# The query computed and split first, its feature forms made from it by a 0/1 matrix in two products instead of three

## The chip, the cores and the metric

The kernel runs on all 8 cores of one Trainium2 chip, one sequence of 512 tokens per core, without communication between cores. The metric is the device time in microseconds of the slowest core. A core has TensorE (matrix products, PE in the profile), VectorE (DVE), ScalarE (ACT), GpSimd (POOL) and SyncE (SP, which issues DMAs).

## The reference

The input x is 8 sequences of 512 tokens with 128 numbers each. The block is a "macaron": half a feed-forward, an attention, half a feed-forward, each added to x, each on a normalized x. The feed-forward is a mixture of 8 experts (128 to 512 to 128), of which the two with the highest router value count for a token. The attention is linear, with a second-order Taylor feature map:

```python
def second_taylor_expansion(x):          # x: one head's 16 numbers
    x2 = einsum('...i,...j->...ij', x, x) * 0.5 ** 0.5
    return concatenate([ones, x, x2.reshape(256)], axis=-1)

normed = rms_norm(x, gamma)
q, k, v = heads(normed @ w_q), heads_of_two(normed @ w_kv)   # 8 heads of 16
q = second_taylor_expansion(q * 16 ** -0.5)
k = second_taylor_expansion(k)
kv_state = einsum('bhnd,bhne->bhde', k, v)
den = einsum('bhnd,bhd->bhn', q, sum(k, over tokens))
out = einsum('bhnd,bhde->bhne', q, kv_state) / maximum(den, EPS)
return out @ w_out

x = x + 0.5 * ffn(layernorm(x)); x = x + attn(layernorm(x)); x = x + 0.5 * ffn(layernorm(x))
```

## The kernel before, in words

**Precision.** Products run in the fp32r type. Each operand is kept as a rounded high part and a low part, the residue; a product is then three products accumulated in PSUM: high x high, high x low, low x high (`three`, lines 767 to 770). ScalarE writes the high parts (a copy that rounds), and VectorE or GpSimd subtracts to get the low ones.

**Query features.** A product of two numbers a*b is had from squares: (a+b)^2, a^2 and b^2, with the key's side arranged to match. So the kernel needs, for each token, sums q_i + q_j of a head's query and the q_i themselves. They are linear in the normalized x, so before the change they are 10 *forms* (`QCH`), each 128 rows of (token-wise) x times a 128x128 weight matrix `wu[:, j, :]`. `wu` is built while the first feed-forward runs: ScalarE scales w_q by gamma and 16^-0.5 into several places (`scale_weights`, line 642, units 8 to 15), GpSimd adds pairs of columns (`join_weights`, line 527, units 18 to 21), ScalarE rounds `wu` to `wu_h` (`round_weights`, line 660, units 22 and 23), GpSimd subtracts to get `wu_l` (`attention_lo`, line 541, units 24 and 25).

**Halves.** The tokens go in two halves of 256 (g = 0, 1). `query_forms(g, p)` (line 953) makes a pair of forms: 2 x 3 products of 256 columns into one of two PSUM banks of `z`. ScalarE squares the pair into `phq` (`square`, line 684). A pair may go into its bank when the pair before the last has been squared (`q_squared`).

**Keys and values.** `keys_values(g)` multiplies by the key and value weights (line 935). For half 1 it works on the raw x (`transpose_raw`, `raw_hi`, `raw_lo`), and ScalarE applies rstd while it copies (`copy_kv`, line 669). VectorE and GpSimd make the key features (`key_features`, `key_pairs`), `sum_keys` sums them into a state in PSUM bank `N`, VectorE copies this (`kvs`), `transpose_kv` turns it, and `place_kvA` (ScalarE) and `place_kvB` (VectorE) place it. `heads_den(g)` (banks `DEN` and `Q`) and `heads_out(g)` (bank `N`) multiply it by `phq`. VectorE floors and inverts the denominators and divides; `project(g)` applies w_out.

**Order.** Each engine's program is written out by hand and runs strictly in its order; semaphores join them. The two feed-forwards are loops over units (`ffn`), in which TensorE's second product lags the first by three units. What the change touches stands between the two loops: on TensorE lines 1096 to 1125, on ScalarE 745 to 763, on VectorE 1431 to 1456. The order on TensorE before:

```python
ffn(FFN1); transpose_sum(1); query_forms(0, 0); transpose_raw(); query_forms(0, 1); query_forms(0, 2)
keys_values(1); ...; sum_keys(0); sum_keys(1); query_forms(0, 3); sum_keys(HC); sum_keys(HC + 1)
transpose_xn(LN_ATTN + 1); query_forms(0, 4); transpose_kv(); query_forms(1, 0); heads_den(0); heads_out(0)
query_forms(1, 1); ...; project(0); query_forms(1, 2..4); transpose_xn(LN2); keep_busy(3); ...; ffn(FFN2)
```

`heads_den(1)`, `heads_out(1)` and `project(1)` stand inside the second feed-forward's first units.

Of the kernel before, what the change touches and what calls it, by code (L numbers as in the profile page):

```python
# [160 lines left out]

SCALE_UNITS, JOIN_UNITS, ROUND_UNITS, LO_UNITS = (8, 9, 10, 11, 12, 14, 15), (18, 20, 21), (20, 22, 23), (24, 25)
PROJECT_UNIT = {1: 1, 2: 2, 3: 5, 4: 9, 5: 11, 6: 13, 7: 15}
# [19 lines left out]
def macaron(nc, x_d, gamma_d, wq_d, wkv_d, wo_d, gw_d, gb_d, w1_d, b1_d, w2_d, b2_d, out_d):  # L183
    with ExitStack() as ctx:
# [21 lines left out]
        gam, gam_q = sb("gam", [P, 1]), sb("gam_q", [P, 1])  # L206
        wu_h, wu_l = sb("wu_h", [P, QCH, P], F32R), sb("wu_l", [P, QCH, P], F32R)
        wkv_h, wkv_l = sb("wkv_h", [P, KVW], F32R), sb("wkv_l", [P, KVW], F32R)
# [41 lines left out]
        def place(where, *shape):  # L250
# [9 lines left out]
        wq = place("phq", HEADS, DH).rearrange("p (h i) -> p h i", h=HEADS)  # L260
        wq_w = place("phq", HEADS, KW).rearrange("p (h i) -> p h i", h=HEADS)
        wkv, wkv_f = place("phq", 2 * D), place("phq", KVW)
        kvs = place("stage", HG, FF).rearrange("p (k f) -> p k f", k=HG)
# [38 lines left out]
            [sem(f"w_hi{n}") for n in range(PARTS)], [sem(f"w_lo{n}") for n in range(PARTS)], sem("gw_split"))  # L302
        gam_ready, attn_scaled, wu_zeroed, wu_joined, wk_step, attn_rounded, wkv_ready, wu_ready = (
            sem(n) for n in
            ("gam_ready", "attn_scaled", "wu_zeroed", "wu_joined", "wk_step", "attn_rounded", "wkv_ready", "wu_ready"))
        z_done, h_hi, h_lo = sem("z_done"), sem("h_hi"), sem("h_lo")
# [36 lines left out]
        RES1, RES_ATTN, RES2 = 0, NH, 2 * NH  # L343
        POOL_HEADS = (HEADS, 3)

        def half(g):
# [120 lines left out]
        def _(pool):  # L467
# [72 lines left out]

            def attention_lo(step):
                part = slice(step * QCH // 2, (step + 1) * QCH // 2)
                pool.wait_ge(attn_rounded, step + 2)
                pool.tensor_tensor(wu_l[:, part, :], wu[:, part, :], wu_h[:, part, :].bitcast(F32),
                                   ALU.subtract).then_inc(wu_ready, 1)

# [7 lines left out]
            def ffn(f):  # L554
                for u in range(UNITS + LAG + 2):
                    if f == FFN1:
                        for n in range(PARTS):
                            if POOL_LO.get(n) == u:
                                split_part(n)
                        if u == 3:  # L560
                            constants()
                        if u in JOIN_UNITS:
                            join_weights(JOIN_UNITS.index(u))
                        if u in LO_UNITS:
                            attention_lo(LO_UNITS.index(u))
# [24 lines left out]
        def _(act):  # L590
# [51 lines left out]
            def scale_weights(step):  # L642


                act.wait_ge(attn_loaded, 3 * 16)
                act.wait_ge(gam_ready, 1)
                k_in = wkv[:, 0:D].rearrange("p (h i) -> p h i", h=HEADS)
                k_out = wkv_f[:, 0:C_T].rearrange("p (h i) -> p h i", h=HEADS)
                wuA = wu[:, 0:HEADS, :].rearrange("p h (d i) -> p h d i", d=ND)
                wuB = wu[:, HEADS:QCH, :].rearrange("p k (j f) -> p (k j) f", f=QUAD)  # L650
                if step == 6:
                    act.wait_ge(wu_zeroed, 1)
                out, src, by = (
                    (k_out[:, :, 0:DH], k_in, gam), (k_out[:, :, DH:KW], k_in[:, :, 0:ND], gam),
                    (wkv_f[:, C_V:KVW], wkv[:, D:2 * D], gam),
                    (wq_w[:, :, 0:DH], wq, gam_q), (wq_w[:, :, DH:KW], wq[:, :, 0:ND], gam_q),
                    (wuA[:, :, 0, :], wq, gam_q), (wuB[:, :, FB_LIN:FB_ONE], wq, gam_q))[step]
                act.activation(out, src, ACT.Copy, scale=by[:, 0:1]).then_inc(attn_scaled, 1)

            def round_weights(step):  # L660
                if step == 0:
                    act.wait_ge(wkv_centred, 1)
                    act.activation(wkv_h[:, :], M[:, 0:KVW], ACT.Copy).then_inc(attn_rounded, 1)
                else:
                    part = slice((step - 1) * QCH // 2, step * QCH // 2)
                    act.wait_ge(wu_joined, len(JOIN_UNITS))
                    act.activation(wu_h[:, part, :], wu[:, part, :], ACT.Copy).then_inc(attn_rounded, 1)

# [8 lines left out]
            def place_kv(t):  # L677
# [3 lines left out]
                act.activation(phk[:, t, :, FA + FB_LIN:FA + FB_ONE], kw[:, t, :, 0:DH], ACT.Copy)  # L681
                act.activation(phk[:, t, :, FA + FB_ONE], ksum[:, t, :], ACT.Copy, scale=-1.0, bias=2.0).then_inc(v_copied, 1)

            def square(g, p):
# [59 lines left out]
            round_xT(LN1)  # L744
            ffn(FFN1)
            square(0, 0)
            act.wait_ge(raw_full, 1)
# [9 lines left out]
            place_kvA()  # L757
            square(0, 4)
            for p in range(QCH // 2 - 1):
                square(1, p)  # L760
# [5 lines left out]
        def _(pe):  # L766
# [168 lines left out]
            def keys_values(g):  # L935
# [10 lines left out]
                for c in range(HC):  # L946
# [4 lines left out]
                    pe.matmul(KV_c[c], t_lo[:, tok[c]], wkv_h[:, :], start=False, stop=True).then_inc(kv_full, 1)  # L951

            def query_forms(g, p):

                n = g * QCH // 2 + p
                if p == 0:
                    xT_ready(LN_ATTN + g)
                if n < 2:
                    pe.wait_ge(h_lo, UNITS)
                    pe.wait_ge(wu_ready, 2)  # L960
                else:
                    pe.wait_ge(q_squared, n - 1)
                for a in range(2):
                    j = 2 * p + a
                    mm = three(z[:, n % 2, a, :], wu_h[:, j, :], wu_l[:, j, :], nTh[:, half(g)], nTl[:, half(g)],
                               True, True)
                mm.then_inc(q_full, 1)
# [127 lines left out]
            keep_busy(3)  # L1095
            ffn(FFN1)
            transpose_sum(1)
            query_forms(0, 0)
# [31 lines left out]
        def _(dve):  # L1130
# [163 lines left out]
            def place_kvB():  # L1294
# [148 lines left out]
            split_xT(LN_ATTN + 1)  # L1443
            place_kvB()
            invert_den(0)
            invert_den(1)
# [40 lines left out]
```

## Time and profile before

| what | value |
|---|---|
| median of 3 runs | 148.79 us (148.75 to 164.47) |
| the profiled execution | 148.6 us, span 146.9 us (slowest of 8 cores, 145.7 to 146.9) |
| TensorE busy | 138.9 us, 95% of the span |
| VectorE busy | 98.5 us, 67% |
| ScalarE busy | 69.7 us, 47% |
| GpSimd busy | 47.9 us, 33% |
| TensorE's share of the chain that ended last | 74% (VectorE 8%, GpSimd 2%, ScalarE 2%, issue 12%) |

The span goes from the first to the last instruction of a core. The matrix products are pipelined: a row's duration is the latency of the instruction, and the distance between two starts is what one costs. The first feed-forward's last products start at 67.78 us and the second's first at 88.83 us. In rows of the timeline a bracket gives the time for which the engine stood idle before the row, and what released it.

### The profile page before, as it was taken

The page shows a single profiled execution, that of the slowest core. Times are in us where ns is not written, and L with a number is a line of the kernel's source. Part 1 is how long each engine was busy: PE and PEld are TensorE (multiplying, and loading weights), DVE is VectorE, ACT ScalarE, POOL GpSimd, SP SyncE. Part 2 cuts the span into 40 slices and gives each one's busy share as a digit, 9 for nine tenths or more (in the row PEclk, how much of TensorE's full clock was granted, in tenths as well). Part 3 has the DMA queues.
Part 4 walks back from the last instruction along what each step waited for, and adds up shares of the span by engine and source line. Part 5 has one row for each costly group of instructions (what it writes and reads, how often), then busy time and mean ns, then how long its engine had stood idle before and what let it go on. Part 6 is the DMA issues. An engine that isn't in the chain of part 4 may idle for free.

```text
span 146.9 us, 2886 instructions; the slowest of 8 cores (145.7 to 146.9 us)
## 1 busy us (share of the span) xinstructions
PE 138.9 (95%) x1052; PEld 119.3 (81%) x1052; DVE 98.5 (67%) x253; ACT 69.7 (47%) x140; POOL 47.9 (33%) x73
## 2 busy tenths in 40 slices
PE   6999999999999999699979989999799999999992
PEld 6787977777789999698847578689699998888992
DVE  2648896575876766944594754997689747566562
ACT  3037658776754753344755044363343544344410
POOL 7406223346296393316750010000322024032030
PEclk9999999999999999999999999999999999999999
DMA  3669995184012442110000000001100037400602
GB/s 115 56 201 211 252 289 185 36 180 34 4 40 11 36 63 51 25 36 0 0 4 0 4 0 0 7 2 26 46 4 0 2 72 129 91 15 21 36 0 71
DMA packets 10119, 8.65 MB, mean 59 GB/s; under 512 B 1458, under 2 KB 8306, under 8 KB 10106
## 3 DMA queue, kind: packets, MB, share of 16 engines
q1 hardware_dynamic: 9962, 8.22, 27.3%
q10 hardware_dynamic: 144, 0.26, 0.6%
q8 instruction: 8, 0.13, 0.4%
q14 instruction: 5, 0.04, 0.1%
HBM read 8.16 MB, written 0.29 MB: 58 GB/s over the span
## 4 chain that ended last, share of the span: by engine, by line
PE 74%; issue 12%; DVE 8%; POOL 2%; ACT 2%; DVEq 0%; POOLq 0%; ACTq 0%
PE z L789 6%; PE z L794 6%; PE z L790 6%; PE y L770 6%; PE y L769 6%; PE y L768 6%; PE N L768 3%; PE y L1087 3%; PE N L770 3%; PE N L769 3%; PE DEN L794 3%; PE DEN L789 3%; PE DEN L790 3%; PE Q L900 3%; POOL rstd L470 2%
## 5 line engine op out<-in xcount | busy, mean ns | idle before, releaser
L594 ACT ACTIVATE hh<-z 128x512 fp32r<-128x512 f32 x46 | 27.5, 598 | 34.7 <-PE z L794 34.4
L1136 DVE SCALAR_TENSOR_TENSOR hl<-z,hh 128x512 fp32r<-128x512 f32 x46 | 31.6, 688 | 18.0 <-ACT hh L594 17.5
L524 POOL TENSOR_TENSOR acc<-acc,gy 128x256 f32<-128x256 f32 (+1 forms) x18 | 16.7, 930 | 42.7 <-DVE gy L1160 42.7
L768 PE MATMUL y<-hh,w2h 128*128 128x256 f32 (+1 forms) x72 | 24.3, 337 | 0.0
L789 PE MATMUL z<-xTh,w1h 128*128 128x256 f32 (+1 forms) x76 | 22.4, 313 | 0.3 <-DVE w1l L1267 0.3
L769 PE MATMUL y<-hl,w2h 128*128 128x256 f32 (+1 forms) x72 | 21.9, 304 | 0.0
L770 PE MATMUL y<-hh,w2l 128*128 128x256 f32 (+1 forms) x72 | 21.9, 304 | 0.0
L790 PE MATMUL z<-xTh,w1l 128*128 128x256 f32 (+1 forms) x76 | 21.6, 303 | 0.0
L794 PE MATMUL z<-xTl,w1h 128*128 128x256 f32 (+1 forms) x76 | 18.1, 303 | 0.0
L1136 DVE SCALAR_TENSOR_TENSOR hl<-DEN,hh 128x512 fp32r<-128x512 f32 x18 | 12.4, 690 | 7.8 <-ACT hh L594 7.6
L594 ACT ACTIVATE hh<-DEN 128x512 fp32r<-128x512 f32 x18 | 10.8, 598 | 11.5 <-PE DEN L794 11.3
L789 PEld LDWEIGHTS z<-xTh,w1h 128*128 128x128 f32 x76 | 14.3, 188 | 1.9 <-issue 0.6
L516 POOL TENSOR_TENSOR w2l<-stage,w2h 128x512 fp32r<-128x512 f32 x8 | 10.3, 1293 | 16.4 <-ACT w2h L640 16.4
L470 POOL TENSOR_TENSOR rstd<-var,mhalf 128x2 f32<-128x2 f32 x6 | 4.4, 726 | 32.7 <-DVE var L1186 28.3
L768 PEld LDWEIGHTS y<-hh,w2h 128*128 128x128 f32 x72 | 13.5, 188 | 1.8 <-issue 0.7
L769 PEld LDWEIGHTS y<-hl,w2h 128*128 128x128 f32 x72 | 13.6, 189 | 1.7 <-issue 1.2
L790 PEld LDWEIGHTS z<-xTh,w1l 128*128 128x128 f32 x76 | 14.3, 189 | 0.7
L770 PEld LDWEIGHTS y<-hh,w2l 128*128 128x128 f32 x72 | 13.5, 188 | 0.7
L794 PEld LDWEIGHTS z<-xTl,w1h 128*128 128x128 f32 x76 | 12.1, 189 | 0.7
L768 PE MATMUL N<-hh,w2h 128*128 128x256 f32 (+1 forms) x32 | 10.8, 336 | 0.0
L769 PE MATMUL N<-hl,w2h 128*128 128x256 f32 (+1 forms) x32 | 9.8, 307 | 0.0
L770 PE MATMUL N<-hh,w2l 128*128 128x256 f32 (+1 forms) x32 | 9.8, 307 | 0.0
(226 smaller groups left out, 283.9 us busy)
## 6 DMA issues: line engine op xcount, KB each, us to landing
stage<-in_w SPq DMA_DIRECT2D x15, 256.0 KB, 6.2
gate<-gates_dr SPq DMA_DIRECT2D x14, 128.0 KB, 4.6
gate<-gates_dr SPq DMA_DIRECT2D x6, 256.0 KB, 5.6
stage<-in_w ACTq DMA_DIRECT2D x1, 256.0 KB, 3.5
x<-in_x SPq DMA_DIRECT2D x2, 128.0 KB, 3.6
out<-x SPq DMA_DIRECT2D x2, 128.0 KB, 1.7
phq<-in_wkv SPq DMA_DIRECT2D x1, 128.0 KB, 6.2
phq<-in_wq SPq DMA_DIRECT2D x1, 64.0 KB, 6.6
```

What stands on the lines that cost most here:

```text
L470: pool.tensor_tensor(rstd[:, chunks(o % NH)], var[:, chunks(o % NH)], mhalf[:, :], ALU.pow).then_inc(rstd_ready, 1)
L516: pool.tensor_tensor(part_lo[n][rows], stage[rows, n, :], part_hi[n][rows].bitcast(F32), ALU.subtract).then_inc(w_lo[n], 1)
L524: pool.tensor_tensor(acc[:, tokens(q)], acc[:, tokens(q)], gy[:, q % 2, 0:width(q)], ALU.add).then_inc(acc_done, 1)
L594: act.activation(hh[:, v % RING, :], z_of(v), ACT.Relu).then_inc(h_hi, 1)
L768: pe.matmul(out, a_hi, b_hi, start=start, stop=False)
L769: pe.matmul(out, a_hi, b_lo, start=False, stop=False)
L770: return pe.matmul(out, a_lo, b_hi, start=False, stop=stop)
L789: pe.matmul(out[:, cc * w:(cc + 1) * w], w1h[:, e, col], x_hi, start=(cc == 0), stop=False)
L790: pe.matmul(out[:, cc * w:(cc + 1) * w], w1l[:, e, col], x_hi, start=False, stop=False)
L794: mm = pe.matmul(out[:, cc * w:(cc + 1) * w], w1h[:, e, col], x_lo, start=False, stop=(cc == len(cols) - 1))
L900: mm = pe.matmul(projected(e), less_last[:, :], stage[:, 2 * e, :], start=True, stop=(e >= COLUMN_EXPERTS))
L1136: dve.scalar_tensor_tensor(hl[:, v % RING, :], z_of(v), 0.0, hh[:, v % RING, :].bitcast(F32), ALU.max, ALU.subtract).then_inc(h_lo, 1)
```

## The change

The scaled w_q (`wq_s`) is now itself split into `wq_h` and `wq_l`. TensorE first computes the query of a half from it (`queries(g)`, three products of 256 columns, into the first half of PSUM bank `DEN` for g = 0 and `N` for g = 1). ScalarE rounds it (`round_query`), VectorE subtracts (`split_query`). The matrix `wu` now holds sums of columns of the identity, so only zeros and ones; its rounded copy `forms_of` has no residue. A form is then two products: `forms_of` times the query's high part and times its low part. `queries(0)` stands before `transpose_sum(1)`, `queries(1)` behind `transpose_kv()`, and the pair (1, 0) moves behind `heads_out(0)`, the pair (1, 1) behind `project(0)`.

```diff
-SCALE_UNITS, JOIN_UNITS, ROUND_UNITS, LO_UNITS = (8, 9, 10, 11, 12, 14, 15), (18, 20, 21), (20, 22, 23), (24, 25)
+SCALE_UNITS, JOIN_UNITS, ROUND_UNITS, LO_UNITS = (8, 9, 10, 11, 12, 14, 15, 16), (18, 20, 21), (20, 22, 23, 24), (25,)
...
-        wu_h, wu_l = sb("wu_h", [P, QCH, P], F32R), sb("wu_l", [P, QCH, P], F32R)
+        forms_of = sb("forms_of", [P, QCH, P], F32R)
+        wq_h, wq_l = sb("wq_h", [P, P], F32R), sb("wq_l", [P, P], F32R)
+        qh, ql = sb("qh", [P, T], F32R), sb("ql", [P, T], F32R)
...
+        def query_bank(g):
+            return (DEN, N)[g][:, 0:TH]
...
-            def attention_lo(step):
-                part = slice(step * QCH // 2, (step + 1) * QCH // 2)
-                pool.wait_ge(attn_rounded, step + 2)
-                pool.tensor_tensor(wu_l[:, part, :], wu[:, part, :], wu_h[:, part, :].bitcast(F32),
-                                   ALU.subtract).then_inc(wu_ready, 1)
+            def attention_lo():
+                pool.wait_ge(attn_rounded, 4)
+                pool.tensor_tensor(wq_l[:, :], wq_s, wq_h[:, :].bitcast(F32), ALU.subtract).then_inc(wq_ready, 1)
...
+                one = ident[:, :].rearrange("p (h i) -> p h i", h=HEADS)
...
-                    (wq_w[:, :, 0:DH], wq, gam_q), (wq_w[:, :, DH:KW], wq[:, :, 0:ND], gam_q),
-                    (wuA[:, :, 0, :], wq, gam_q), (wuB[:, :, FB_LIN:FB_ONE], wq, gam_q))[step]
+                    (wq_w[:, :, 0:DH], one, 1.0), (wq_w[:, :, DH:KW], one[:, :, 0:ND], 1.0),
+                    (wuA[:, :, 0, :], one, 1.0), (wuB[:, :, FB_LIN:FB_ONE], one, 1.0),
+                    (wq_s, wq.rearrange("p h i -> p (h i)"), gam_q[:, 0:1]))[step]
...
+                else:
+                    act.wait_ge(attn_scaled, len(SCALE_UNITS))
+                    act.activation(wq_h[:, :], wq_s, ACT.Copy).then_inc(attn_rounded, 1)
...
+            def round_query(g):
+                act.wait_ge(query_full, g + 1)
+                act.activation(qh[:, half(g)], query_bank(g), ACT.Copy).then_inc(query_hi, 1)
...
             ffn(FFN1)
+            round_query(0)
             square(0, 0)
...
             square(0, 4)
+            round_query(1)
             for p in range(QCH // 2 - 1):
                 square(1, p)
...
+            def queries(g):
+
+                xT_ready(LN_ATTN + g)
+                if g == 0:
+                    pe.wait_ge(h_lo, UNITS)
+                    pe.wait_ge(wq_ready, 1)
+                else:
+                    pe.wait_ge(kvs_ready, 1)
+                three(query_bank(g), wq_h[:, :], wq_l[:, :], nTh[:, half(g)], nTl[:, half(g)], True, True).then_inc(query_full, 1)
+
             def query_forms(g, p):
 
                 n = g * QCH // 2 + p
                 if p == 0:
-                    xT_ready(LN_ATTN + g)
+                    pe.wait_ge(query_hi, g + 1)
+                    pe.wait_ge(query_lo, g + 1)
                 if n < 2:
                     pe.wait_ge(h_lo, UNITS)
-                    pe.wait_ge(wu_ready, 2)
...
-                    mm = three(z[:, n % 2, a, :], wu_h[:, j, :], wu_l[:, j, :], nTh[:, half(g)], nTl[:, half(g)],
-                               True, True)
+                    pe.matmul(z[:, n % 2, a, :], forms_of[:, j, :], qh[:, half(g)], start=True, stop=False)
+                    mm = pe.matmul(z[:, n % 2, a, :], forms_of[:, j, :], ql[:, half(g)], start=False, stop=True)
...
             ffn(FFN1)
+            queries(0)
             transpose_sum(1)
...
             transpose_kv()
+            queries(1)
+            heads_den(0)
+            pe.wait_ge(query_lo, NH)
+            heads_out(0)
             query_forms(1, 0)
-            heads_den(0)
-            heads_out(0)
-            query_forms(1, 1)
             pe.wait_ge(wo_loaded, 16)
             project(0)
-            for p in range(2, QCH // 2):
+            for p in range(1, QCH // 2):
                 query_forms(1, p)
...
+            def split_query(g):
+                dve.wait_ge(query_hi, g + 1)
+                dve.tensor_tensor(ql[:, half(g)], query_bank(g), qh[:, half(g)].bitcast(F32), ALU.subtract).then_inc(query_lo, 1)
...
             ffn(FFN1)
+            split_query(0)
             add_ffn(RES1 + 1, 1)
...
             place_kvB()
+            split_query(1)
             invert_den(0)
```

## Rows read from the trace of the kernel before

**Rows 1.** Head of the page: the span.
```profile
span 146.9 us, 2886 instructions; the slowest of 8 cores (145.7 to 146.9 us)
```

**Rows 2.** Busy time by stretch: us of each engine and instructions, granted clock (PEclk), DMA.
```profile
67.90:88.80 20.90, 19.10 (x234) 15.01 (x233) 12.72 (x39) 9.13 (x23) 7.38 (x7) 1.00 0.01 2
...
74.00:78.00 4.00, 2.95 (x50) 2.02 (x43) 3.65 (x9) 1.63 (x8) 1.70 (x2) 1.00 0.00 0
```

**Rows 3.** Timeline of TensorE around the first forms: start, duration, line, operation, tiles.
```profile
67.78 0.28 PE L770 MATMUL y<-hh,w2l 128*128 128x256 f32 x1
...
68.24 0.68 PE L830 MATMUL M<-ident,acc 128*128 128x128 f32 x4 [0.18 <-POOL acc L524]
...
68.76 0.61 PE L834 MATMUL M<-ident,gy 128*128 128x128 f32 x4
...
69.13 0.36 PE L768 MATMUL z<-nTh,wu_h 128*128 128x256 f32 x1
...
69.33 0.28 PE L769 MATMUL z<-nTl,wu_h 128*128 128x256 f32 x1
...
69.80 0.28 PE L770 MATMUL z<-nTh,wu_l 128*128 128x256 f32 x1
```

**Rows 4.** Timelines of VectorE, ScalarE and GpSimd in the same stretch.
```profile
68.10 0.48 DVE L1160 SCALAR_TENSOR_TENSOR gy<-y,b2c,gate 128x256 f32<-128x256 f32 x1 [0.59 <-PE y L770]
...
69.41 0.42 DVE L1272 SCALAR_TENSOR_TENSOR x<-M,x 128x256 f32<-128x256 f32 x1 [0.83 <-PE M L834]
...
70.12 0.60 ACT L688 ACTIVATE phq<-z 128x512 f32<-128x512 f32 x1 [2.48 <-PE z L770]
...
70.61 0.38 ACT L748 ACTIVATE xTh<-M 128x256 fp32r<-128x256 f32 x1
...
71.10 0.42 DVE L1435 TENSOR_TENSOR xTl<-M,xTh 128x256 fp32r<-128x256 f32 x1 [0.46 <-ACT xTh L748]
...
71.96 0.82 POOL L470 TENSOR_TENSOR rstd<-var,mhalf 128x2 f32<-128x2 f32 x1 [0.30 <-DVE var L1183]
```

**Rows 5.** Timeline of TensorE from the key features to the second feed-forward.
```profile
75.90 0.75 PE L977 MATMUL N<-stage,vp 128*32 128x160 f32 x16 [0.81 <-DVE stage L1291]
...
78.56 0.38 PE L985 MATMUL DEN<-ident,stage 128*128 128x128 f32 x2
...
79.13 0.38 PE L768 MATMUL z<-nTh,wu_h 128*128 128x256 f32 x1
...
80.01 0.64 PE L1000 MATMUL DEN<-phq,stage 128*32 128x128 f32 x16
...
82.89 0.65 PE L1006 MATMUL N<-phq,stage 128*64 128x256 f32 x4
...
84.28 0.60 PE L1028 MATMUL M<-wo,stage 128*128 128x128 f32 x4
...
87.82 0.44 PE L850 MATMUL M<-ident,xn 128*128 128x128 f32 x2 [0.57 <-DVE xn L1195]
```

**Rows 6.** Timelines of VectorE and ScalarE in the same stretch.
```profile
77.71 0.49 DVE L1442 COPY stage<-N 128x320 f32<-128x320 f32 x1 [0.35 <-PE N L977]
...
78.46 0.42 DVE L1203 TENSOR_TENSOR nTl<-M,nTh 128x256 fp32r<-128x256 f32 x1 [0.26 <-ACT nTh L612]
...
79.04 0.45 ACT L697 ACTIVATE stage<-DEN 128x128 f32<-128x128 f32 x2 [0.60 <-PE DEN L985]
...
79.37 0.69 ACT L688 ACTIVATE phq<-z,bias 128x512 f32<-128x512 f32 x1
...
81.07 0.29 DVE L1307 TENSOR_SCALAR stage<-DEN 128x128 f32<-128x128 f32 x1 [1.24 <-PE DEN L1006]
...
83.59 0.42 DVE L1315 TENSOR_TENSOR stage<-N,stage 128x256 f32<-128x256 f32 x1
```

**Rows 7.** Timelines of ScalarE and GpSimd: a scaling and the wide residues.
```profile
38.55 0.39 ACT L658 ACTIVATE phq<-phq,gam_q 128x128 f32<-128x128 f32 x1
...
51.79 3.12 POOL L544 TENSOR_TENSOR wu_l<-phq,wu_h 128x640 fp32r<-128x640 f32 x2
```

More of the change, by code:

```diff
@@ L261, in macaron @@
         wq_w = place("phq", HEADS, KW).rearrange("p (h i) -> p h i", h=HEADS)
+        wq_s = place("phq", D)
         wkv, wkv_f = place("phq", 2 * D), place("phq", KVW)
@@ L302, in macaron @@
             [sem(f"w_hi{n}") for n in range(PARTS)], [sem(f"w_lo{n}") for n in range(PARTS)], sem("gw_split"))
-        gam_ready, attn_scaled, wu_zeroed, wu_joined, wk_step, attn_rounded, wkv_ready, wu_ready = (
+        gam_ready, attn_scaled, wu_zeroed, wu_joined, wk_step, attn_rounded, wkv_ready, wq_ready = (
             sem(n) for n in
-            ("gam_ready", "attn_scaled", "wu_zeroed", "wu_joined", "wk_step", "attn_rounded", "wkv_ready", "wu_ready"))
+            ("gam_ready", "attn_scaled", "wu_zeroed", "wu_joined", "wk_step", "attn_rounded", "wkv_ready", "wq_ready"))
+        query_full, query_hi, query_lo = sem("query_full"), sem("query_hi"), sem("query_lo")
         z_done, h_hi, h_lo = sem("z_done"), sem("h_hi"), sem("h_lo")
@@ L564, in ffn @@
                         if u in LO_UNITS:
-                            attention_lo(LO_UNITS.index(u))
+                            attention_lo()
                         if u == 29:
@@ L652, in scale_weights @@
                     act.wait_ge(wu_zeroed, 1)
+                one = ident[:, :].rearrange("p (h i) -> p h i", h=HEADS)
                 out, src, by = (
-                    (k_out[:, :, 0:DH], k_in, gam), (k_out[:, :, DH:KW], k_in[:, :, 0:ND], gam),
-                    (wkv_f[:, C_V:KVW], wkv[:, D:2 * D], gam),
-                    (wq_w[:, :, 0:DH], wq, gam_q), (wq_w[:, :, DH:KW], wq[:, :, 0:ND], gam_q),
-                    (wuA[:, :, 0, :], wq, gam_q), (wuB[:, :, FB_LIN:FB_ONE], wq, gam_q))[step]
-                act.activation(out, src, ACT.Copy, scale=by[:, 0:1]).then_inc(attn_scaled, 1)
+                    (k_out[:, :, 0:DH], k_in, gam[:, 0:1]), (k_out[:, :, DH:KW], k_in[:, :, 0:ND], gam[:, 0:1]),
+                    (wkv_f[:, C_V:KVW], wkv[:, D:2 * D], gam[:, 0:1]),
+                    (wq_w[:, :, 0:DH], one, 1.0), (wq_w[:, :, DH:KW], one[:, :, 0:ND], 1.0),
+                    (wuA[:, :, 0, :], one, 1.0), (wuB[:, :, FB_LIN:FB_ONE], one, 1.0),
+                    (wq_s, wq.rearrange("p h i -> p (h i)"), gam_q[:, 0:1]))[step]
+                act.activation(out, src, ACT.Copy, scale=by).then_inc(attn_scaled, 1)
             def round_weights(step):
@@ L663, in round_weights @@
                     act.activation(wkv_h[:, :], M[:, 0:KVW], ACT.Copy).then_inc(attn_rounded, 1)
-                else:
+                elif step < 3:
                     part = slice((step - 1) * QCH // 2, step * QCH // 2)
                     act.wait_ge(wu_joined, len(JOIN_UNITS))
-                    act.activation(wu_h[:, part, :], wu[:, part, :], ACT.Copy).then_inc(attn_rounded, 1)
+                    act.activation(forms_of[:, part, :], wu[:, part, :], ACT.Copy).then_inc(attn_rounded, 1)
+                else:
+                    act.wait_ge(attn_scaled, len(SCALE_UNITS))
+                    act.activation(wq_h[:, :], wq_s, ACT.Copy).then_inc(attn_rounded, 1)
             def copy_kv(g, c):
```

## The prediction, made blind

> **What bounds the kernel now.** I read the busy shares first, then the chain of waits, then the stretch between the two feed-forward halves instruction by instruction. The span is 146.9 us [rows 1]. The profiled execution took 148.6 us, so 1.7 us lie around the span; the runs shown have a median of 148.79 us, 0.19 us above it. I make the sum against 148.6 and add the 0.19 at the end. 2% of the time, 3.0 us, is about what a measurement of this kernel can tell from no change.
>
> The diff touches three places: weight preparation beside the first feed-forward, and the two attention stages between the feed-forwards. The attention stretch, 67.90 to 88.80 us, is 20.9 us long and TensorE is busy in 19.10 of it [rows 2]. That looks like a TensorE bound, and it is not one throughout: the reader is to see rows whose start is set by TensorE's own order, and rows whose start is set by ScalarE, VectorE or GpSimd. In the first part, up to about 77.6 us, the path runs from the first pair of query forms through their square (70.12), the rounding of the raw x behind it (70.61), its residue (71.10), the rstd of half 1 (71.96) and then through the key features; TensorE waits 0.81 us for these at 75.90 [rows 3, 4, 5]. From 78.56 to 84.28 us it is TensorE's order [rows 5]. From 84.28 to 87.82 it is latency again: projection, residual, statistics, rstd, normalized x, transpose, and TensorE's next step waits 0.57 us [rows 5].
>
> **What the change removes and adds.** A query product with 256 columns takes one slot: from 69.33 to 69.80 there are four, 0.1175 us each [rows 3]. (The 0.28 us of one row are its latency.) The first one behind transposes takes 0.20 (69.13 to 69.33) [rows 3]. Before, 10 forms x 3 products x 2 halves = 60 products. After, 10 x 2 x 2 = 40, and 3 for the query of each half = 46. So 14 slots go, 14 x 0.1175 = 1.64 us, seven in each half. This is the most that TensorE can give back; the question is how much lies on the path. All 8 cores run dense products here. The row says a slot of 0.1175 us at a granted clock of 1.00 of 2.4 GHz [rows 2, 3]. The Trainium skill (TensorE: Matmul & The Clock Gate, "Part 1: The HAM clock gate") says to budget 1.95 GHz for sustained dense work on all cores, by which a slot would be some 0.13 us, the 14 slots 1.84 us and the sum below -0.6 instead of -0.5, an estimate. The trace does not agree: its slots are shorter.
>
> *Beside the first feed-forward.* ScalarE gets one more scaling (nearest row 0.39 us [rows 7]) and one more rounding of 128x128 (0.39 as well). TensorE is fed by ScalarE through a ring with a lag of three units, and both additions fall in units where neither transposes nor routing wait. GpSimd loses both residues of the wide matrix, 3.12 us [rows 7], and gets one of 128x128, about a tenth of the columns. None of it is waited for before 67.9 us. The cover is TensorE's own work; without it the cost would be 0.8 us, with it I take 0. Both ends: -0.1 (GpSimd less in the way) to +0.4 (half of the scaling work seen).
>
> *Half 0, up to the first square.* TensorE finishes the feed-forward's last product slot at about 67.90 (67.78 + 0.12) and then waits for the accumulator, until 68.24 [rows 3]. The three query products fit in this hole: 67.90, 68.02, 68.13, next slot 68.25. Cost to the transposes of the sum: 0.01 us. The query is complete at 68.13 + 0.28 = 68.41. ScalarE is idle (2.48 us before 70.12 [rows 4]) and starts some 0.04 later, as it does at 70.12 behind the last form product (69.80 + 0.28 = 70.08 [rows 3, 4]); a 256-column rounding takes 0.38 (70.61) [rows 4], so it ends at 68.83. VectorE has its last gating until 68.58 (68.10 + 0.48) and starts 0.03 to 0.11 behind ScalarE (71.10 against 70.61 + 0.38 is 0.11) [rows 4]; a 256-column split is 0.42, so it ends between 69.28 and 69.36. The add that is queued behind it on VectorE starts at 69.41 [rows 4], so it just fits. The forms started at 69.13; now they start at 69.33 to 69.42, since TensorE has nothing else ahead of them. Four products instead of six: the last ends at start + 0.20 + 2 x 0.1175 + 0.28, that is 70.05 to 70.14, where it was 70.08. So the square at 70.12 moves by -0.03 to +0.06; **I take +0.05**. The chain behind it goes along one to one. The hand-off swallows what the two products gave. Bounds: 0.0 and +0.35, the latter if the three products sit in front of the transposes in full.
>
> *Half 0, the other four pairs.* They lose 8 slots, 0.94 us, and all of it is cover: rstd comes from VectorE and GpSimd, the key features from VectorE. TensorE's wait at 75.90 only gets longer, from 0.81 to about 1.0 us. Gain 0, for the first three pairs. The last pair (0,4) stands behind the transposes of x at 77.6, two slots shorter: the transposes of the key-value state need the copy of it, which is ready at 77.71 + 0.49 = 78.20 [rows 6]. They started at 78.56 and now at 78.56 - 0.235 = 78.33. Gain 0.23.
>
> *Half 1.* Then comes the query of half 1. It needs nTl, ready at 78.46 + 0.42 = 78.88 [rows 6], plus 0.06 to TensorE: 78.95. TensorE's own order would permit 79.13 - 0.23 = 78.90 [rows 5], so 0.05 is lost. The denominators started at 80.01, behind six products from 79.13; three products from 78.95 put them at 80.01 - 0.18 - 0.35 = 79.48. Their operands are ready: the state's transposes move 0.23 earlier, so ScalarE's two placements (79.04) end near 79.26, its square of pair (0,4) (79.37, 0.69) near 79.83 [rows 6]. The second part of the first denominator begins 0.57 in, at 80.05, and finds it. The first denominator ends at about 80.51 (before: ready for VectorE at 81.07 [rows 6], less 0.53 = 80.54). Now the added work: ScalarE's rounding of the query stands behind the square, 79.83 to 80.16; VectorE's split waits for it, 80.22 to 80.68 at the latest, and the floor of the denominator is queued behind the split. So it starts at 80.70 rather than 80.54: gain 0.37 instead of 0.53. The numerators overwrite the query's bank and wait for the split too, but TensorE gets there at about 81.4 only. VectorE takes 2.52 us from the first floor to the division (81.07 to 83.59 [rows 6]), thus 83.22, and the numerators end at 82.89 + 0.65 - 0.51 = 83.03 [rows 5], so VectorE sets it. Quotient at 83.64, TensorE at 83.70. Form pair (1,0) fills the time between (four slots from about 82.96, to 83.51). Before, the quotient was ready at 84.01 but the projection had to wait for the six products of pair (1,1), until 84.28 [rows 5, 6]. **Gain 84.28 - 83.70 = 0.58 us.** Bounds: 0.3 (ScalarE's rounding and the split some 0.3 later) and 0.75.
>
> *Behind the projection.* Four pairs are now behind it instead of three, 16 products instead of 18. Two banks are shared with the squares (0.60 us each [rows 4]): by that alternation I get the fourth pair issued by 86.7 us, and the transposes of the normalized x come at 87.82 - 0.58 = 87.24 [rows 5]. 0.5 us of cover; the whole 0.58 goes through. ScalarE's fourth square ends near 86.9, before its rounding of that x. From 88.8 on the second feed-forward only starts earlier.
>
> **Sum:** 0 + 0.05 + 0 - 0.58 = -0.53 us. 148.6 - 0.5 = 148.1 for a profiled execution, 148.79 - 0.5 = **148.3 us** as a median.
>
> **Rivals.**
> *A, the forecast:* most of the removed products are cover, 0.5 us come from the half-1 order. 147.9 to 148.6. Chance 0.62.
> *B, slower: the hand-off takes the place of the products.* Place: the query's way ScalarE, VectorE, TensorE before pair (0,0). Price: each 0.1 us by which the split ends behind 69.36 puts the square, and with VectorE's add behind the split also the raw x, 0.1 us later. With the upper bound of +0.35, the +0.3 beside the feed-forward and half 1 reduced to -0.3: +0.35, 149.1 us. It decides when the split ends behind about 69.9. For it: a margin of only 0.05 us at 69.41. Against it: TensorE's hole of 0.34 us and idle ScalarE. Chance 0.14.
> *C, no change:* half 1 gains 0.58 and it is taken back, because pairs (1,1) to (1,4) with their squares arrive behind 87.24, or the split holds the reciprocals. 148.7 to 148.8. Against: 0.5 us of cover. Chance 0.14.
> *D, all slots count:* -1.64 us, 147.1. Against: the 0.81 us wait at 75.90 shows that half 0 isn't TensorE's. A middle is 147.5. Chance 0.07.
> *E, the clock:* TensorE is busy in 2.95 of the 4.00 us from 74 to 78, with a granted clock of 1.00 [rows 2], and the change thins exactly this stretch by four slots. If the clock fell to its lower level, 1.2 GHz, there, the 5.7 us of TensorE's order from 78.56 to 84.28 [rows 5] would double: +5.7 - 0.5, 154 us. Against: the added idle time is 0.2 us in one place. Chance 0.03. This is the rule of the Trainium skill (TensorE: Matmul & The Clock Gate, "Part 1: The HAM clock gate") that speaks against the change: activity keeps the full rate up, and half rate is what an idle engine falls back to. No row here shows the fall inside the stretch.
>
> **Numbers.** The range is 147.5 to 149.1: it takes in A, C, nearly all of B and the middle of D, and leaves out E and the rest of D. Faster by over 2% (under 145.8) lies beyond the 1.64 us, 0.02 for what I don't see; slower by over 2% is E, 0.03; within 2%: 0.95.
>
> **What the changed profile would show.** (1) Query products in the hole behind the last feed-forward product, transposes of the sum as early as before. (2) The first form of pair (0,0) released by VectorE's split, 0.2 to 0.3 us later than 69.13, its square at 70.1 to 70.2. (3) TensorE's wait for the key features longer than 0.81. (4) Denominators about 0.5 us earlier, the floor right behind the split. (5) The projection at 83.7 to 83.8, released by the quotient. (6) Transposes of the normalized x waiting for VectorE, with pair (1,4) done. Wrong it would be if (2) is later than 70.4, if the floor comes behind 81.0, if step (6) is released by a square, or if the first feed-forward ends at another time than 67.9.

## The result

The changed kernel takes **148.19 us** (median of 7 executions, 148.15 to 148.39) against 148.75 us before. The ratio is 0.9968, 95% interval 0.9956 to 0.9981: 0.5 us faster; the forecast was 148.3 us. (Some executions, of before and of variants, took 164 to 166 us with a lower clock on one die; the ratios leave them out.)

The head of the page and its chain by engine, after:

```profile
span 146.5 us, 2866 instructions; the slowest of 8 cores (145.2 to 146.5 us)
...
PE 138.1 (94%) x1038; PEld 117.9 (80%) x1038; DVE 99.4 (68%) x255; ACT 70.3 (48%) x144; POOL 45.3 (31%) x72
...
PE 75%; issue 12%; DVE 7%; ACT 2%; POOL 2%; DVEq 0%; POOLq 0%; ACTq 0%
```

TensorE is busy 0.8 us less than before. Where the time went is read from the stretch between the feed-forwards. TensorE's timeline in it, slowest core (start, duration; a bracket gives the idle time before it and its releaser):

```profile
67.92 0.28 PE L786 MATMUL y<-hh,w2l 128*128 128x256 f32 x1
68.03 0.28 PE L784 MATMUL DEN<-nTh,wq_h 128*128 128x256 f32 x1
...
68.25 0.28 PE L786 MATMUL DEN<-nTh,wq_l 128*128 128x256 f32 x1
68.43 0.68 PE L846 MATMUL M<-ident,acc 128*128 128x128 f32 x4
...
69.51 0.36 PE L991 MATMUL z<-qh,forms_of 128*128 128x256 f32 x1
...
76.08 0.75 PE L1003 MATMUL N<-stage,vp 128*32 128x160 f32 x16 [1.30 <-DVE stage L1319]
...
78.50 0.38 PE L1011 MATMUL DEN<-ident,stage 128*128 128x128 f32 x2
...
79.17 0.36 PE L784 MATMUL N<-nTh,wq_h 128*128 128x256 f32 x1
...
79.68 0.65 PE L1026 MATMUL DEN<-phq,stage 128*32 128x128 f32 x16
...
83.84 0.68 PE L1054 MATMUL M<-wo,stage 128*128 128x128 f32 x4
...
87.46 0.44 PE L866 MATMUL M<-ident,xn 128*128 128x128 f32 x2 [0.55 <-DVE xn L1223]
```

The first feed-forward ends at 68.03 on this core, where it was 67.90 [rows 3]. The 0.13 us arose before the changed stretch, and cores of one execution differ here by more (66.5 to 68.1), so times are read against it. The query products fill the hole (68.03 to 68.25), the transposes of the sum follow at 68.43, the first form at 69.51. TensorE's wait for the key features is 1.30 us, from 0.81 [rows 5]. The denominators start at 79.68 (80.01), the projection at 83.84 (84.28), the transposes of the normalized x at 87.46 (87.82) [rows 5]. The other engines, after:

```profile
68.57 0.38 ACT L696 ACTIVATE qh<-DEN 128x256 fp32r<-128x256 f32 x1 [0.73 <-PE DEN L786]
...
68.98 0.42 DVE L1333 TENSOR_TENSOR ql<-DEN,qh 128x256 fp32r<-128x256 f32 x1 [0.27 <-ACT qh L696]
...
70.25 0.60 ACT L702 ACTIVATE phq<-z 128x512 f32<-128x512 f32 x1 [1.30 <-PE z L992]
...
71.57 0.29 DVE L1209 TENSOR_SCALAR flat<-mv 128x2 f32<-128x2 f32 x1
...
68.25 3.59 POOL L557 TENSOR_TENSOR stage<-kv 128x896 f32<-128x896 f32 x2
72.14 0.82 POOL L477 TENSOR_TENSOR rstd<-var,mhalf 128x2 f32<-128x2 f32 x1 [0.31 <-DVE var L1211]
...
80.31 0.42 DVE L1333 TENSOR_TENSOR ql<-N,qh 128x256 fp32r<-128x256 f32 x1 [0.54 <-ACT qh L696]
80.74 0.29 DVE L1339 TENSOR_SCALAR stage<-DEN 128x128 f32<-128x128 f32 x1
...
83.27 0.43 DVE L1347 TENSOR_TENSOR stage<-N,stage 128x256 f32<-128x256 f32 x1
```

To tell differences of 0.1 us apart I divided the stretch at the same instructions in every kernel. Each figure is the median over the 8 cores of one profiled execution, in us. *s1* goes from the end of the feed-forward's last slot to the first square (ScalarE), *s2* from there to the rounding of the normalized x of half 1 (78.05 before), *s3* to the first denominator product, *s4* to the projection, and *s5* to the transposes of the normalized x. The runs `e_...` are explained below. Three cores of e_two and one of after ran part of the stretch at a lower clock; the medians hide what that cost them.

```
                   s1     s2     s1+s2   s3     s4     s5    to next feed-forward   ratio to before
before            2.26   7.94   10.19   1.97   4.28   3.54        20.98             1
after             2.24   7.96   10.19   1.47   4.16   3.62        20.44             0.9968
e_order           2.24   7.95   10.18   1.58   4.28   3.54        20.59             0.9975
e_two             1.99   8.17   10.20   1.58   4.16   3.62        20.56             0.9999
e_two_fill        2.00   8.17   10.16   1.57   4.16   3.61        20.52             0.9972
e_two_fill_pool   2.04   7.92    9.95   1.58   4.16   3.61        20.30             0.9957
e_late            2.52   7.84   10.36   1.47   4.30   3.61        20.74             0.9985
e_forms_first     2.24   7.94   10.18   3.26   4.16   3.62        22.21             1.0087
e_dve             2.23   7.45    9.68   1.47   4.16   3.61        19.93             0.9921
```

From the next feed-forward's start to the end of the span it is 58.04 us before and 58.05 after: what is gained between the feed-forwards is kept, and nothing is gained elsewhere.

### The profile page after: what moved, and what is told of

The parts are those of the page before. It is cut to its first block, busy times and chain, and to the rows that moved or that the text cites. A ratio compares the mean times of both kernels' runs of the same rounds, so it can differ in the third digit from the quotient of the medians.

```text
span 146.5 us, 2866 instructions; the slowest of 8 cores (145.2 to 146.5 us)
## 1 busy us (share of the span) xinstructions
PE 138.1 (94%) x1038; PEld 117.9 (80%) x1038; DVE 99.4 (68%) x255; ACT 70.3 (48%) x144; POOL 45.3 (31%) x72
## 4 chain that ended last, share of the span: by engine, by line
PE 75%; issue 12%; DVE 7%; ACT 2%; POOL 2%; DVEq 0%; POOLq 0%; ACTq 0%
PE z L805 6%; PE y L785 6%; PE y L786 6%; PE y L784 6%; PE z L810 6%; PE z L806 6%; PE N L784 4%; PE y L1113 3%; PE N L785 3%; PE N L786 3%; PE Q L916 3%; PE DEN L810 3%; PE DEN L805 3%; PE DEN L806 3%; POOL rstd L477 2%
## 5 line engine op out<-in xcount | busy, mean ns | idle before, releaser
L785 PE MATMUL y<-hl,w2h 128*128 128x256 f32 (+1 forms) x72 | 21.9, 304 | 0.0
L786 PE MATMUL y<-hh,w2l 128*128 128x256 f32 (+1 forms) x72 | 21.9, 304 | 0.0
```

The costliest lines, as they stand in the source:

```text
L785: pe.matmul(out, a_hi, b_lo, start=False, stop=False)
L786: return pe.matmul(out, a_lo, b_hi, start=False, stop=stop)
```

## The experiments

### Which part of the change pays: e_order

```diff
             transpose_kv()
-            query_forms(1, 0)
             heads_den(0)
             heads_out(0)
-            query_forms(1, 1)
+            query_forms(1, 0)
             pe.wait_ge(wo_loaded, 16)
             project(0)
-            for p in range(2, QCH // 2):
+            for p in range(1, QCH // 2):
```

> The kernel before with one thing of the change: on TensorE the denominators and numerators of half 0 stand right behind the turned state, pair (1,0) behind them, pair (1,1) behind the projection. Forms stay at three products, no query is computed. Theory 1 (the order of half 1 is what pays): the denominators start when ScalarE's placement permits it, 79.49 + 0.06 = 79.55 instead of 80.01; the six products of pair (1,0) end behind the numerators at about 83.8, the projection starts at 83.85 instead of 84.28; -0.4 us, i.e. nearly all that the change brought. Rival (the product slots taken off the path pay, the order only makes room for the hand-off): -0.1 us or nothing.

Measured: 148.41 us, ratio 0.9975 (0.9966 to 0.9983), -0.4 us. Three quarters of the gain come from moving two lines of TensorE's order, without any query. TensorE there, core 2:

```profile
79.80 0.65 PE L1000 MATMUL DEN<-phq,stage 128*32 128x128 f32 x16 [0.43 <-ACT stage L697]
...
83.27 0.38 PE L768 MATMUL z<-nTh,wu_h 128*128 128x256 f32 x1
...
84.07 0.60 PE L1028 MATMUL M<-wo,stage 128*128 128x128 f32 x4
```

The denominators now wait 0.43 us for ScalarE's placement. The six products of pair (1,0) put off the projection to 84.07, though VectorE divides at 83.38 and so has the quotient at 83.81. What the query computed first and its two-product forms add shows against this: s3 1.58 to 1.47, s4 4.28 to 4.16, s5 0.08 worse; together 0.15 us in the traces and 0.1 us in the ratios, whose intervals overlap.

### What product slots are worth, and the clock: e_two, e_two_fill, e_fill

e_two is the kernel before with `three(...)` in the forms replaced by its first two products; it leaves out the product with the weights' low part.

> The kernel before with the third product of every form (low part of the weights times high part of x) left out, 20 slots of 0.1175 us fewer, the order and everything else as before. It shows what product slots are worth where they stand. Theory 1: only those of pairs (0,0), (0,4), (1,0), (1,1) lie on the path, two each: 0.24 + 0.24 + 0.24 + 0.2 = -0.9 us, and TensorE's wait at 75.90 grows from 0.8 to about 1.3 us. Rival 'every slot counts': -2.35 us. Rival 'all cover but the half-1 pairs': -0.45 us.

Measured: 148.72 us, ratio 0.9999 (0.9991 to 1.0008). Twenty slots are gone and nothing is gained. 35 of the 88 cores of its 11 executions had a mean granted clock of 0.988, and the slowest core was one of them each time; none of the 200 cores of the executions of before beside it did. Core 0, by stretch (duration, then busy time and instructions of TensorE, its weight loads, VectorE, ScalarE and GpSimd, the granted clock, and the DMA's share and GB/s):

```profile
75.00:76.00 1.00, 0.75 (x16) 0.42 (x16) 1.00 (x4) 0.00 (x0) 0.00 (x0) 1.00 0.06 16
...
78.00:79.00 1.00, 1.00 (x21) 0.60 (x19) 0.29 (x1) 0.21 (x2) 0.00 (x0) 0.50 0.00 0
...
80.00:81.00 1.00, 1.00 (x21) 0.65 (x20) 0.00 (x0) 0.60 (x1) 0.00 (x0) 0.79 0.00 0
```

Its hole ahead of the key sums, on TensorE's timeline, and two form products behind it:

```profile
75.17 0.75 PE L977 MATMUL N<-stage,vp 128*32 128x160 f32 x16 [1.50 <-DVE stage L1291]
...
77.64 0.41 PE L965 MATMUL z<-nTh,wu_h 128*128 128x256 f32 x1
77.85 0.41 PE L966 MATMUL z<-nTl,wu_h 128*128 128x256 f32 x1
```

Behind 1.50 and 0.24 us of idling the granted clock is 0.50, TensorE's 1.2 GHz level; a form product takes 0.21 us there (77.64 to 77.85) instead of 0.1175. The three cores hit in this execution need 21.9 us from the end of the one feed-forward to the start of the next, the five others 20.5 to 20.6. The changed kernel does the same, but seldom: on 3 of 56 cores. Core 4 of its profile:

```profile
75.00:76.00 1.00, 0.76 (x20) 0.39 (x12) 0.99 (x5) 0.00 (x0) 0.00 (x0) 0.81 0.00 0
76.00:77.00 1.00, 1.00 (x14) 0.49 (x7) 0.16 (x1) 0.00 (x0) 0.00 (x0) 0.50 0.00 0
...
79.00:80.00 1.00, 1.00 (x25) 0.79 (x19) 0.49 (x2) 1.00 (x4) 0.00 (x0) 0.98 0.00 0
```

That core needed 8.74 us in s2 where the others needed about 7.96, and 2.10 us in s3 instead of 1.47: 1.4 us more in all. It was still not the slowest of its execution (146.4 us against 146.5). The Trainium skill (TensorE: Matmul & The Clock Gate, "Part 1: The HAM clock gate") says that activity releases the throttle and that an idle engine is found at half rate. The trace agrees as to the direction: the clock fell behind idle time. Two runs put filler products (`keep_busy(6)`, in e_fill `keep_busy(5)`) behind `query_forms(0, 3)`, into the hole:

> The kernel before without the third product of every form, as in the run e_two (148.72 us, where a mean clock of 0.988 stood on 2 to 5 cores of each execution), now with six filler products (12 slots of about 0.11 us) in TensorE's hole ahead of the key sums of half 1. Theory 1 (the time from the last feed-forward product to the next feed-forward was 20.56 us on cores that kept their clock, against 20.98 before, and the clock alone took it back): no core at 0.988, 148.4 us, -0.4 us against before. Rival 'the clock fell for another reason, or is not what costs': 148.7 us again.

Measured: 148.34 us, 0.9972 (0.9962 to 0.9982); none of 64 cores lost its clock. The fillers compute nothing and bring back 0.4 us: the fall of the clock had taken it. On the five cores of e_two that kept their clock, the stretch is as long as in e_two_fill (20.5 to 20.6 us against 20.52). With the clock held, the rival that took all but the half-1 pairs for cover (-0.45 us) is the one that fits.

> The changed kernel with five filler products (ten slots of about 0.11 us) in TensorE's hole ahead of the key sums of half 1, where the profile of the changed kernel shows 1.30 us idle and, on core 4 alone, the granted clock falling to 0.50 right behind the hole, at about 75.6 to 79.0. Theory 1 (the thinner stretch lets the clock fall on some core in some runs, 0.8 us on that core): no core shows a mean clock of 0.988 any more; median of the slowest core 0 to -0.1 us, since the core hit is seldom the slowest. Rival 'the fall has another cause than the hole': 0.988 is still seen on some core. Rival 'the fillers are in the way': +0.1 us or more, key sums later than 76.1.

Measured: 148.31 us, 0.9967 (0.9956 to 0.9978); none of 56 cores. The time is that of the changed kernel. 3 in 56 against none is too few to call the fall ended, and the fall cost the changed kernel nothing that can be measured: its three executions with a fallen core took 148.15 to 148.27, the four without 148.17 to 148.39. The cores hit had spans of 146.4 to 146.5 us. Without the 1.4 us they would have been among the shortest of their executions, at 145.0 to 145.1 us, an estimate, and so the loss mostly stayed hidden behind the other cores. In e_two each execution had 2 to 5 cores hit.

### What holds half 0: e_two_fill_pool, e_late

Even with the clock held, e_two_fill gained 0.4 us, not the 0.9 that I had expected of these twenty slots in e_two: s1 is 0.26 shorter than before, and s1 + s2 only 0.03. From the transposes of the sum (68.24) to rstd (71.96) [rows 3, 4] it is 3.72 us before, 3.71 after and 3.72 in e_two. VectorE and GpSimd of e_two, core 5:

```profile
69.85 0.42 DVE L1435 TENSOR_TENSOR xTl<-M,xTh 128x256 fp32r<-128x256 f32 x1 [0.22 <-ACT xTh L748]
70.20 0.48 DVE L1181 TENSOR_SCALAR flat<-mv 128x2 f32<-128x2 f32 x1
70.71 0.16 DVE L1183 SCALAR_TENSOR_TENSOR var<-mv,flat 128x2 f32<-128x2 f32 x1
...
67.06 3.59 POOL L552 TENSOR_TENSOR stage<-kv 128x896 f32<-128x896 f32 x2
70.95 0.82 POOL L470 TENSOR_TENSOR rstd<-var,mhalf 128x2 f32<-128x2 f32 x1 [0.30 <-DVE var L1183]
```

VectorE's small `flat` (2 columns) runs from 70.20 to 70.68, until GpSimd's key pairs end at 70.65 (67.06 + 3.59), and rstd stands behind these pairs in GpSimd's own order too. The kernel before shows the same, with less time to wait:

```profile
71.44 0.24 DVE L1181 TENSOR_SCALAR flat<-mv 128x2 f32<-128x2 f32 x1
...
68.06 3.59 POOL L552 TENSOR_TENSOR stage<-kv 128x896 f32<-128x896 f32 x2
```

The pairs end at 71.65 and `flat` at 71.68; in the changed kernel it is 71.84 and 71.86. The next run takes three heads of the second chunk from GpSimd (the lines that follow from it are left out):

```diff
-        POOL_HEADS = (HEADS, 3)                      # by half
+        POOL_HEADS = (8, 5, 3, 3)                    # by chunk of 128 tokens; VectorE does the others
```

> The run e_two_fill with three of the eight heads' key pairs of the second chunk of half 0 moved from GpSimd to VectorE, which does them behind the variance, in a time in which it is idle. Theory 2 (in half 0 the rstd of half 1 is held by GpSimd's two key-pair instructions, 3.59 us from the accumulator on, not by the chain square, raw x, residue: from the transposes of the sum to rstd it is 3.72 us before, 3.71 after and 3.71 in e_two, although the square of e_two is 0.24 us earlier): the two slots ahead of the first square count now, another -0.2 us against e_two_fill. Rival (the chain through the square sets rstd, as the prediction had it): 0.0, or slightly slower by VectorE's extra work.

Measured: 148.17 us, 0.9957 (0.9945 to 0.997), 0.2 us better than e_two_fill. The two intervals overlap; in the traces it is 20.30 against 20.52 us. On its core 5:

```profile
71.47 0.16 DVE L1184 TENSOR_SCALAR flat<-mv 128x2 f32<-128x2 f32 x1
...
68.33 2.99 POOL L554 TENSOR_TENSOR stage<-kv 128x896 f32<-128x896 f32 x2
71.90 0.90 POOL L470 TENSOR_TENSOR rstd<-var,mhalf 128x2 f32<-128x2 f32 x1 [0.58 <-DVE var L1186]
```

`flat` takes 0.16 us instead of 0.48, and the way from the transposes to rstd 3.39 us instead of 3.72. So GpSimd's 3.59 us of key pairs held it. The next run goes in the other direction and makes the hand-off later, by a second rounding into a spare tile:

```diff
                 act.wait_ge(query_full, g + 1)
+                act.activation(spare[:, half(g)], query_bank(g), ACT.Copy)
                 act.activation(qh[:, half(g)], query_bank(g), ACT.Copy).then_inc(query_hi, 1)
```

> The changed kernel with each of ScalarE's two roundings of the query preceded by one more of the same size into a spare tile, so that both hand-offs come about 0.28 us later. It prices the prediction's slower rival. By the prediction's steps both count one to one: +0.28 in half 0 (first square, raw x, rstd) and +0.28 in half 1 (the floor of the first denominator is queued behind the split, which ends at 80.73 and lets it start at 80.74): +0.55 us, 148.75 us. Theory 2 (half 0 is held by GpSimd): in half 0 what exceeds the small slack only, +0.15 to +0.25, together +0.4 to +0.5. Rival 'the hand-offs are covered': 0.

Measured: 148.53 us, 0.9985 (0.9976 to 0.9994): 0.25 us more than the changed kernel by the ratios, whose intervals just overlap, and 0.30 by the traces. In half 0 s1 grows by 0.28 and s1 + s2 by 0.17: the hand-off has 0.11 us of slack before it counts. In half 1 s4 grows by 0.14 only, though the split came 0.27 us later against the denominators (0.90 behind their start instead of 0.63):

```profile
80.65 0.42 DVE L1335 TENSOR_TENSOR ql<-N,qh 128x256 fp32r<-128x256 f32 x1 [0.81 <-ACT qh L698]
80.99 0.28 DVE L1341 TENSOR_SCALAR stage<-DEN 128x128 f32<-128x128 f32 x1
```

### Was the pair's move needed: e_forms_first

The changed kernel with `query_forms(1, 0)` ahead of `heads_den(0)`.

> The changed kernel with pair (1,0) put back ahead of the denominators of half 0, as it stood before the change. Theory 1: pair (1,0) waits for the split of the query of half 1 (80.73 in the changed kernel), everything behind it is TensorE's order: denominators at about 81.4 instead of 79.68, projection about 85.4 instead of 83.84; +1.6 us against the changed kernel, 149.8 us, slower than before by 1 us. Rival 'the hand-off is short, the move of the pair was not needed': up to +0.4 us against the changed kernel, still below before.

Measured: 150.07 us, 1.0087 (1.0074 to 1.01). TensorE, core 6:

```profile
80.83 0.36 PE L991 MATMUL z<-qh,forms_of 128*128 128x256 f32 x1 [1.07 <-ACT qh L696]
...
81.47 0.65 PE L1026 MATMUL DEN<-phq,stage 128*32 128x128 f32 x16
...
85.63 0.68 PE L1054 MATMUL M<-wo,stage 128*128 128x128 f32 x4 [0.62 <-DVE stage L1346]
```

It waits 1.07 us, and the profile names ScalarE's `qh`; VectorE's split, at 80.30 for 0.42, is the later of the two that it waits for. s3 is 1.8 us longer: the hand-off and four products, now that nothing stands in TensorE's order to cover the hand-off.

### The bound that neither kernel touches: e_dve, e_before_dve, e_order_dve, e_dve_pool

All key pairs of half 1 on VectorE, `POOL_HEADS = (8, 8, 0, 0)` by chunk, in the changed kernel:

> The changed kernel with all key pairs of half 1 on VectorE (8 heads instead of 5) and none on GpSimd. It asks what sets TensorE's hole and the key features. Theory: VectorE's small instructions there take 0.82 and 0.89 us beside GpSimd's, and 0.21 and 0.28 us without; with GpSimd out of the way two times (1.0 + 0.14 + 0.21) = 2.7 us replace the 3.3 us from 73.72 to 77.01: -0.5 us, 147.7 us, and the hole is shorter. Rival (VectorE's work is what counts, the shared time is no loss): +0.7 us for 60% more elements in the two large instructions.

Measured: **147.58 us**, 0.9921 (0.9908 to 0.9935), none of 40 cores with a fallen clock. The key features of the changed kernel with GpSimd's part, and then those of e_dve, all on VectorE:

```profile
73.72 0.74 DVE L1316 TENSOR_TENSOR stage<-kv 128x560 f32<-128x560 f32 x1 [1.33 <-ACT kv L685]
74.38 0.82 DVE L1318 TENSOR_TENSOR stage<-kv 128x64 f32<-128x64 f32 x1
75.13 0.89 DVE L1319 SCALAR_TENSOR_TENSOR stage<-kv 128x128 f32<-128x128 f32 x1
75.94 0.73 DVE L1316 TENSOR_TENSOR stage<-kv 128x560 f32<-128x560 f32 x1
76.60 0.21 DVE L1318 TENSOR_TENSOR stage<-kv 128x64 f32<-128x64 f32 x1
...
73.77 2.10 POOL L557 TENSOR_TENSOR stage<-kv 128x336 f32<-128x336 f32 x2 [0.81 <-ACT kv L685]
```

```profile
73.69 1.09 DVE L1318 TENSOR_TENSOR stage<-kv 128x896 f32<-128x896 f32 x1 [1.33 <-ACT kv L687]
74.70 0.22 DVE L1320 TENSOR_TENSOR stage<-kv 128x64 f32<-128x64 f32 x1
74.84 0.28 DVE L1321 SCALAR_TENSOR_TENSOR stage<-kv 128x128 f32<-128x128 f32 x1
```

With GpSimd at work (73.77 to 75.87) the same 64 and 128 columns take 0.82 and 0.89 us, without it 0.22 and 0.28; in the changed kernel itself the second chunk's 64 columns, behind GpSimd's work, take 0.21. The Trainium skill (GPSIMD Engine Reference, "1. Specifications") says that GpSimd shares its SBUF interfaces with VectorE, in contention with VectorE's instructions of two SBUF inputs or in a two-port mode. The trace agrees for these two, which have two inputs. It doesn't do so throughout: the 560 columns ahead of them have two inputs too and take 0.74 us beside GpSimd and 0.73 alone. `flat` has one input, and no run shows in which mode it ran.

> The kernel before with the key pairs of half 1 all on VectorE, nothing of the change. Theory: what e_dve gained (147.58 us against 148.19 of the changed kernel, 0.6 us) is independent of the query's form: -0.5 to -0.6 us against before, 148.2 us. Rival (it pays only where TensorE's hole is longer, as in the changed kernel): -0.2 us.

Measured: 148.22 us, 0.9956 (0.994 to 0.9972), -0.6 us. In the traces the stretch is 0.53 us shorter than before, and from the changed kernel to e_dve it was 0.51 us: the gain is independent of the query's form.

> The kernel before with the key pairs of half 1 on VectorE and the changed order of half 1 (denominators and numerators ahead of pair (1,0)), forms still of three products. It stands to e_dve as e_order to the changed kernel. Theory: order again gives 0.4 us, 147.8 us, and the query computed first only the rest to 147.58, some 0.15 to 0.2 us. Rival (with a shorter hole there is less cover for the twenty third products, so that the two-product form is worth more): 148.0 us or above.

Measured: 147.65 us, 0.9924 (0.9912 to 0.9936). Between it and e_dve lies all that the query computed first brings beyond the order: 0.0003 in the ratios, less than their intervals, and 20.05 against 19.93 us in the traces.

> The run e_dve with three heads' key pairs of the second chunk of half 0 moved from GpSimd to VectorE too. In the kernel of e_two_fill this gave 0.33 us from the transposes of the sum to rstd, and 0.2 us in all. In the changed kernel the first square comes 0.2 us later, behind the hand-off, so the chain through it should set rstd next. Theory 2: 0.05 to 0.1 us only, 147.5 us. Rival (the hand-off costs nothing even then): -0.2 to -0.3 us, 147.3 us.

Measured: 147.71 us, 0.9924 (0.991 to 0.9939): no gain that can be told from e_dve. The way to rstd is 3.58 us, 0.13 shorter, and the whole stretch 19.87 against 19.93. GpSimd now stands idle for 0.85 us before rstd (core 5) and waits for VectorE's variance, so that the chain through the hand-off sets it there, as theory 2 said.

## Why the prediction was right, point by point, and where its steps missed

**The sum.** -0.53 us was forecast; it is -0.54 in the traces, and 148.19 against 148.3 us in the times. Rival A held: the direction, the place of the gain and its size. That the two figures agree to 0.01 us is in part luck, since parts of the sum erred against each other, as follows. The measurement is also finer than I had put it: the interval of the ratio is 0.2 us to either side, not 3.0 us.

**Beside the first feed-forward, 0:** borne out as far as the end goes. On all cores of all kernels it lies between 66.5 and 68.1 us; within that spread, 0.1 us could not be seen.

**Half 0, up to the first square, +0.05:** s1 is 2.24 against 2.26, so the hand-off does swallow what the two products gave. But the step went on "the chain behind it goes along one to one", and this failed. GpSimd's key pairs hold rstd, and the chain through the square has slack: a square 0.26 us earlier (e_two_fill) brings 0.03, one 0.28 later (e_late) costs 0.17. I had read GpSimd's row of rstd [rows 4] as released by VectorE's variance, as the bracket says, and not asked what VectorE's two-column instructions before it stood beside. With the change's shift near zero the error cost nothing; in e_two's expectation it was worth 0.24 us.

**The wait at the key features, "from 0.81 to about 1.0 us":** it is 1.30. Counted from the feed-forward's end, the last product of pair (0,3) starts 0.45 us earlier (74.81 before, 74.49 after, on a core 0.13 later), two slots of its own and the rest from the products ahead of it, and the key features come 0.05 later. I had counted the slots as cover and not added them up. The size of this hole is what rival E hangs on.

**Pair (0,4), -0.23, and the denominators, -0.53:** s3 gives -0.50.

**The floor behind the split, "gain 0.37 instead of 0.53":** mis-sized. The floor starts 1.06 us behind the denominators in both kernels (80.01 to 81.07, 79.68 to 80.74), so the split was done in time and cost nothing; e_late shows some 0.1 us of slack. Against that, the projection starts 0.14 us behind the quotient (83.70 to 83.84), where I had put 0.06. s3 and s4 together give 0.62 us up to the projection where I had 0.58.

**Behind the projection, 0:** mis-sized the other way, +0.08 (s5). Before, the projection stood behind six products with its operand ready. Now the quotient, its stationary operand, is ready at 83.70, the loads and the products start at 83.81 and 83.84, and the result reaches VectorE 0.72 us behind the start, where it was 0.65. The same is in every run in which the quotient is the last to come, and not in e_order. This goes together in all runs; why a product that waits for its operand takes longer was not tested.

**Rivals.** B is real in kind: the hand-off costs 0.25 to 0.3 us if it comes 0.28 us later in both halves, half of one to one. C did not occur. D is refuted by e_two_fill: twenty slots, 2.35 us, gave 0.4. E's fall of the clock happened, which I had given 3 in 100: the place was right, the price wrong. I let the whole of 78.56 to 84.28 run at half rate, 5.7 us. The clock fell at about 75.6 and came back at about 79, and it cost the core that it hit 1.4 us. Of the three cores hit in seven executions one stayed below the slowest core, one was level with it, and one was itself the slowest, at 146.5 us, where the slowest cores of the other executions had 146.4 to 146.7. And "the added idle time is 0.2 us in one place" was 0.5 us, the hole mis-sized as above.

**The change's own idea** is worth little here. Of the 0.5 us the order gives 0.4. With the query computed first the pair (1,0) must move (e_forms_first), and moving it is what paid.

## What to carry to other kernels

Before pricing a removed product, ask whether its slot lies in front of something that waits for TensorE; twenty slots of 0.1175 us in this stretch were worth 0.4 us, and moving six of them behind the denominators was worth as much. A bundled change should be taken apart by its order alone: here two moved lines held three quarters of the gain. And a releaser named in a bracket is the last link only: here a two-column VectorE instruction that took 0.48 us instead of 0.16, and ended with GpSimd's work, was the sign that GpSimd held the chain.

## What the runs showed of the hardware that I had not expected

- A hole of 1.3 to 1.5 us with one of 0.24 us behind it was followed, on some cores, by a granted clock of 0.50 for 3.4 us, which cost the core hit 1.3 to 1.4 us. By runs: with a hole of 0.8 us on none of the 88 cores of e_order and none of the 200 of before beside it, with 1.2 to 1.3 us on 3 of 56 (after) and 2 of 32 (e_forms_first), with 1.18 us on none of 88 (e_late), with 1.5 us on 35 of 88 (e_two), and with fillers in it on none of 120 (e_fill, e_two_fill). It fell on single cores. The page shows the slowest core only: in e_two one slice of its clock row stands at 5, in the changed kernel none does, and there the only sign is a mean clock of 0.988 in the list of cores.
- Some of VectorE's small instructions last about until GpSimd's beside them end: 0.82 for 0.22 us, 0.89 for 0.28, 0.48 for 0.16. Not all do: the split that reads PSUM takes 0.42 us beside GpSimd as elsewhere. 60% more elements on VectorE (0.74 to 1.09 us each) were cheaper than GpSimd's help.
- What stays open: why the clock falls on one core and not on another with the same hole; why GpSimd holds VectorE's small instructions and not the 560 columns ahead of them; and whether the two-product form beyond the order is worth 0.1 us or nothing, since 0.9968 and 0.9975, and 0.9921 and 0.9924, have intervals that overlap.
